# Three cross-attentions on eight cores: the first stage put in another order on every queue, key projections by weights of two heads, five key slots

## The chip, the cores and the metric

The kernel runs on the 8 cores of one Trainium2 chip, each with its own copy of the program and its own 128 rows of the result. The metric is the device time in microseconds (us) of the slowest core. A core has TensorE (PE; PEld is its weight load), VectorE (DVE), ScalarE (ACT), GpSimd (POOL) and SyncE (SP), which work through separate instruction queues and wait for one another by semaphores. Loads from device memory are issued from a queue and carried out by 16 DMA engines.

## The reference

x is [4, 256, 256], the context [4, 256, 256]. Three cross-attentions to the same context follow one another, the first gated, and then a feed-forward block:

```python
# gated: 16 heads of 16; a = layer norm of the CONTEXT
Q, K, V = x @ Wq.T, a @ Wk.T, a @ Wv.T
out = softmax(where(mask, Q K^T * 16**-0.5, -inf)) V
x = x + tanh(gate) * (out @ Wo.T)
# twice: 16 heads of 128; keys and values from the context as it is, and one bias key and value
for i in (1, 2):
    h = layer_norm(x)
    q, k, v = h @ wq + bq, ctx @ wk + bk, ctx @ wv + bv      # k, v with bias_k, bias_v appended
    x = x + softmax(q k^T / sqrt(128)) v @ wo + bo
h = layer_norm(x)
x = x + gelu(h @ w_fc1 + b_fc1) @ w_fc2 + b_fc2
```

## The kernel before

Each core holds 128 rows of x and the 256 rows of its batch's context. The heads of 128 go in pairs (p = 0 to 15 over the two layers) and their weights in quads of four heads (n = 0 to 7, 512 KB for each of wv, wk, wq and wo). Products that need more than one pass are made of three passes of fp32r: each operand X is split into XH, its rounded part, and XL, the rest (`three_passes`, lines 265 to 269). For wv and wk, ACT makes the H half (line 717) and POOL the L half (line 1081), in halves of 512 columns.

Keys and values depend on the context alone, so their projections are filler: items (V, n, tt), a quad's values for 128 rows of the context, and (K, p), a pair's keys, are listed by step in the tables GATED_FILL, END_FILL and STEP_FILL, and TensorE does them while another engine works on a softmax. ACT_HI and POOL_LO say at which step the weights' halves are split. The program of each engine is written out by hand; an engine does its instructions in the order in which they stand, and waits where one has to wait. Loads all stand on SP's queue: the opening's first, then a list ordered by step; a wv or wk load waits until the quad two before has been split, a wo half until DVE (line 918) and POOL (line 1089) have split the half before in the same raw buffer.

The opening: c_rows (context) gets statistics and a layer norm (c_n), is transposed, and scaled with columns of prm into anT, one half by ACT (line 693), one by DVE (line 966); xt is x transposed, Q0 its queries; k0H and k0L are the gated keys, two groups of heads (`gated_keys(0)`, `gated_keys(1)`), v0p the gated values (`gated_rows`, line 491). `gated_scores(k)` (line 517) makes the scores of pair k of eight, `gated_maxima` (line 953) adds the mask maskb and takes the maxima, ACT does the exponentials (line 726), DVE normalises (line 878), TensorE transposes (line 502). beta, the values' bias less that of the bias key, is worked out on POOL (line 1097), written to a buffer in device memory (beta_rows) and read back for all 128 partitions, a quad at a time. The deviation of every layer norm is a root on ACT, whose function table is loaded for it and loaded back (line 702); DVE takes the reciprocal (line 861). keep_warm (line 445) multiplies zeros.

Of the kernel before, what the change touches and what calls it, by code (L numbers as in the profile page):

```python
# [16 lines left out]
ACT = mybir.ActivationFunctionType  # L17
# [5 lines left out]
P = 128  # L23
# [7 lines left out]
EPS = 1e-5  # L31
# [16 lines left out]
QUADS = LAYERS * HEADS // QUAD  # L48
LQ = HEADS // QUAD
# [7 lines left out]
WARM_UP = 10  # L57
VSLOTS = 4
PT_SLOTS = 4
# [23 lines left out]
GATED_FILL = {1: [(V, 0, 0)], 2: [(V, 0, 1)], 3: [(K, 0)], 4: [(K, 1)], 5: [(V, 1, 0)], 6: [(V, 1, 1)], 7: [(K, 2)],  # L83
              8: [(K, 3)], 9: [(V, 2, 0)]}
END_FILL = [
    {"transposes": [], "values": [(V, 2, 1)], "output": [(V, 3, 0), (V, 3, 1)], "norm": [(K, 4)], "queries": [(K, 5)]},
# [4 lines left out]
    0: [(K, 6)], 1: [(K, 7)], 2: [(K, 8)], 3: [], 4: [(K, 9)], 5: [(V, 4, 0)], 6: [(V, 4, 1)], 7: [(V, 5, 0)],  # L91
# [44 lines left out]
def build_program(nc, x_rows, x_t, ctx_rows, ctx_t, mask_rows, cols, ident_in, w0q, w0k, w0v, w0o,  # L136
                  wv, wk, wq, wo, bv_rows, out_rows, w1, w2, out):
    with ExitStack() as ctx:
# [26 lines left out]
        ln_sd, ln_rstd = sb("ln_sd", [P, TT]), sb("ln_rstd", [P, TT])  # L165
        ctxH, ctxL = sb("ctxH", [P, KT, SEQ], F32R), sb("ctxL", [P, KT, SEQ], F32R)
# [19 lines left out]
        kH, kL = sb("kH", [P, VSLOTS, QUAD, KW], F32R), sb("kL", [P, VSLOTS, QUAD, KW], F32R)  # L186
# [36 lines left out]
        d_bv, d_rows_out = sem("d_bv"), sem("d_rows_out")  # L223
        d_wo = [sem(f"d_wo{h}") for h in range(2)]
# [10 lines left out]
        consts = sem("consts")  # L235
# [55 lines left out]

        def heads_bank(p, h):
# [15 lines left out]
        def _(sp):  # L308
# [11 lines left out]

            def load_beta(n):
# [65 lines left out]
        def _(pe):  # L387
# [72 lines left out]
            mm.then_inc(x_tr, 1)  # L460
            for tt in range(TT):
# [24 lines left out]
            def gated_rows():  # L486
                dst = a_ps
                pe.wait_ge(d_w0v, 16)
                for tt in range(TT):
                    for kt in range(KT):  # L490
                        mm = pe.matmul(dst[:, tt * HID:(tt + 1) * HID], anT[:, kt, tt * P:(tt + 1) * P],
                                       w0v_s[:, kt, :], start=kt == 0, stop=kt == KT - 1)
                mm.then_inc(v0_mm, 1)
# [710 lines left out]
```

## Time and profile before

| | us |
|---|---|
| median of 3 runs (lowest, highest) | 154.23 (153.26, 154.24) |
| the profiled execution | 154.91 |
| its longest span, core 2 (shortest, core 1) | 153.1 (147.8) |

| engine, core 2 | busy us | share of the span |
|---|---|---|
| PE | 142.2 | 93% |
| DVE | 103.5 | 68% |
| ACT | 101.8 | 67% |
| POOL | 74.1 | 48% |

The span goes from a core's first instruction to its last. A share is a mean over stages with different limits; the rows below show single stages. PEclk is the TensorE clock that was granted, as a share of 2.4 GHz. In a row of the timeline the bracket says how long the engine had been idle, and what it waited for. All rows are of core 2 unless they say otherwise.

### The profile page before, as it was taken

What the parts mean: (1) busy time and instruction counts of PE and PEld (TensorE: products, weight loads), DVE (VectorE), ACT (ScalarE), POOL (GpSimd) and SP (SyncE); (2) the same over time, 40 slices, a digit from 0 to 9 for tenths busy, and PEclk for the clock granted to TensorE, in tenths of its full rate; (3) what the DMA queues carried; (4) which work ended last, traced back from release to release, by engine and by line L of the source; (5) the groups of instructions that cost most, each with busy time, mean ns of one, the idle gap of its engine ahead of it and who ended that gap; (6) DMA issues with size and microseconds to landing.
All of it is one profiled execution on the core that took longest, in us unless ns stands there. A gap on an engine that the chain in (4) does not pass through costs nothing.

```text
span 153.1 us, 3307 instructions; the slowest of 8 cores (147.8 to 153.1 us)
## 1 busy us (share of the span) xinstructions
PE 142.2 (93%) x1094; PEld 128.9 (84%) x1094; DVE 103.5 (68%) x325; ACT 101.8 (67%) x276; POOL 74.1 (48%) x81
## 2 busy tenths in 40 slices
PE   7966699999999999999679999999999999999993
PEld 7843478868878999999669989999999999979992
DVE  1650938778657488867098893756998998853471
ACT  3552745998877579979646767565979667636550
POOL 3047584489352049838295990001977966300000
PEclk9999869999999999999999999999999999999999
DMA  4986998399829368993884996004769322000001
GB/s 148 162 293 159 206 196 273 46 138 333 266 75 348 151 174 161 104 322 89 283 289 105 269 311 172 4 0 158 317 63 222 141 64 69 9 0 0 4 0 34
DMA packets 8689, 23.58 MB, mean 154 GB/s; under 512 B 1104, under 2 KB 1488, under 8 KB 8416
## 3 DMA queue, kind: packets, MB, share of 16 engines
q1 hardware_dynamic: 8672, 23.36, 57.6%
q8 instruction: 9, 0.15, 0.4%
q14 instruction: 8, 0.07, 0.1%
HBM read 23.21 MB, written 0.15 MB: 153 GB/s over the span
## 4 chain that ended last, share of the span: by engine, by line
PE 55%; DMA 11%; ACT 10%; DVE 9%; issue 7%; POOL 5%; SPq 2%; ACTq 0%; DVEq 0%
DMA wo_raw<-wo 7%; PE ring L267 7%; PE ring L431 6%; PE ring L268 6%; PE ring L269 6%; PE a_ps L593 6%; ACT pr L726 5%; PE pt_ps L502 5%; DMA bv_s<-bv_rows 4%; DVE pr L878 4%; DVE s L953 3%; PE ring L675 2%; PE o_ps L267 2%; PE o_ps L269 2%; PE o_ps L268 2%
## 5 line engine op out<-in xcount | busy, mean ns | idle before, releaser
L1089 POOL TENSOR_TENSOR woL<-wo_raw,woH 128x512 fp32r<-128x512 f32 x15 | 19.3, 1284 | 30.0 <-DVE woH L918 30.0
L1081 POOL TENSOR_TENSOR wvL<-wv_raw,wvH 128x512 fp32r<-128x512 f32 x15 | 19.6, 1313 | 10.2 <-ACT wvH L717 10.2
L1081 POOL TENSOR_TENSOR wkL<-wk_raw,wkH 128x512 fp32r<-128x512 f32 x16 | 20.7, 1312 | 7.4 <-ACT wkH L717 7.3
L878 DVE TENSOR_SCALAR_CACHE_REDUCE pr<-pr,rs 128x256 f32<-128x256 f32 x48 | 21.1, 477 | 0.8
L267 PE MATMUL ring<-ctxH,wkH 128*128 128x256 f32 x64 | 19.0, 297 | 0.0
L734 ACT ACTIVATE pt<-pt_ps 128x512 f32<-128x512 f32 x24 | 14.3, 595 | 6.7 <-PE pt_ps L502 6.6
L502 PE MATMUL pt_ps<-ident,pr 128*128 128x128 f32 x96 | 15.5, 286 | 3.1 <-DVE pr L878 2.7
L726 ACT ACTIVATE pr<-sc,nb 128x257 f32<-128x257 f32 x32 | 14.9, 477 | 4.5 <-DVE nb L871 4.3
L269 PE MATMUL ring<-ctxH,wkL 128*128 128x256 f32 x64 | 17.9, 279 | 0.0
L268 PE MATMUL ring<-ctxL,wkH 128*128 128x256 f32 x64 | 17.9, 279 | 0.0
L431 PE MATMUL ring<-hT,wq_raw 128*128 128x128 f32 x128 | 16.9, 275 | 0.0
L502 PEld LDWEIGHTS pt_ps<-ident,pr 128*128 128x128 f32 x96 | 10.9, 144 | 6.4 <-DVE pr L878 5.7
L894 DVE SCALAR_TENSOR_TENSOR kL<-ring,kH 128x512 fp32r<-128x512 f32 x16 | 11.0, 689 | 7.5 <-ACT kH L741 7.5
L593 PE MATMUL a_ps<-pt,v 128*128 128x128 f32 x120 | 16.0, 276 | 0.0
L431 PEld LDWEIGHTS ring<-hT,wq_raw 128*128 128x128 f32 x128 | 15.7, 191 | 0.2
L761 ACT ACTIVATE aH<-a_ps,prm 128x128 fp32r<-128x128 f32 x30 | 9.4, 366 | 8.5 <-PE a_ps L593 8.4
L593 PEld LDWEIGHTS a_ps<-pt,v 128*128 128x128 f32 x120 | 14.7, 191 | 0.3 <-issue 0.2
L267 PE MATMUL ring<-wvH,ctxH 128*128 128x512 f32 x32 | 14.3, 448 | 0.0
L269 PE MATMUL ring<-wvH,ctxL 128*128 128x512 f32 x32 | 13.1, 408 | 0.0
L268 PE MATMUL ring<-wvL,ctxH 128*128 128x512 f32 x32 | 13.0, 405 | 0.0
L911 DVE SCALAR_TENSOR_TENSOR aL<-a_ps,prm,aH 128x128 fp32r<-128x128 f32 x30 | 9.1, 344 | 4.7 <-ACT aH L761 4.7
L887 DVE TENSOR_TENSOR v<-ring,beta 128x512 f32<-128x512 f32 x16 | 10.9, 685 | 2.0 <-PE ring L269 2.0
(129 smaller groups left out, 375.7 us busy)
## 6 DMA issues: line engine op xcount, KB each, us to landing
wv_raw<-wv SPq DMA_DIRECT2D x8, 512.0 KB, 7.8
wk_raw<-wk SPq DMA_DIRECT2D x8, 512.0 KB, 7.3
wq_raw<-wq SPq DMA_DIRECT2D x8, 512.0 KB, 7.2
wo_raw<-wo SPq DMA_DIRECT2D x16, 256.0 KB, 5.3
beta<-beta_rows SPq DMA_DIRECT2D x8, 256.0 KB, 7.8
w_s<-w SPq DMA_DIRECT2D x2, 1024.0 KB, 7.6
w0o_s<-w0o SPq DMA_DIRECT2D x1, 512.0 KB, 6.8
rows_b<-out_rows SPq DMA_DIRECT2D x1, 384.0 KB, 9.6
```

The lines of the kernel that those rows point to most:

```text
L267: pe.matmul(dst, lhs[0], rhs[0], start=first, stop=False)
L268: pe.matmul(dst, lhs[0], rhs[1], start=False, stop=False)
L269: return pe.matmul(dst, lhs[1], rhs[0], start=False, stop=last)
L431: mm = pe.matmul(dst[:, h * P:(h + 1) * P], wq_raw[:, n % 2, c:c + HD], hT[:, kt, :], start=kt == 0, stop=kt == KT - 1)
L502: mm = pe.transpose(pt_ps[:, c:c + P], pr[:, s % 2, h, tt * P:(tt + 1) * P], ident[:, :])
L593: mm = pe.matmul(heads_bank(p, h), v[:, n % VSLOTS, tt, hh * HD:(hh + 1) * HD], pt[:, (G0 + p) % PT_SLOTS, (h * TT + tt) * P:(h * TT + tt ...
L726: e = act.activation(pr[:, s % 2, h, 0:width], src[:, h, 0:width], ACT.Exp, bias=nb[:, s % 2, h:h + 1], scale=scale, accum_out=sm[:, s % 2 ...
L734: act.activation(pt[:, s % PT_SLOTS, :], pt_ps[:, :], ACT.Copy).then_inc(pt_cp, 1)
L878: t = dve.tensor_scalar(pr[:, s % 2, h, 0:SEQ], pr[:, s % 2, h, 0:SEQ], rs[:, s % 2, h:h + 1], None, ALU.mult, ALU.add, accum_out=told[:, ...
L894: dve.scalar_tensor_tensor(kL[:, n % VSLOTS, hh:hh + 2, 0:SEQ], ring_bank((K, p))[:, :].rearrange("p (h t) -> p h t", h=2), SCALE, as_f32( ...
L1081: pool.tensor_tensor(half(flat(lo[:, n % WSLOTS]), h), half(raw[:, n % 2, :], h), as_f32(half(flat(hi[:, n % WSLOTS]), h)), ALU.subtract). ...
L1089: pool.tensor_tensor(half(flat(woL[:, n % 2]), h), half(wo_raw[:, :], h), as_f32(half(flat(woH[:, n % 2]), h)), ALU.subtract).then_inc(wo_ ...
```

## The change

- SP's opening: w0k goes ahead of prm; mask and bv go to ACT's queue, bv in two loads on 32 partitions of 128 numbers; the wk loads of quads 0 and 1 are split into two of two heads each (256 KB in rows of 1 KB), quad 0's ahead of wv.
- A wk split takes the columns of two heads, and a key projection waits for its two heads' weights alone. K items come ahead of V items in the fill tables, and V0's split is all POOL's.
- TensorE: half the value rows, then the first scores, then the other half and the second gated keys; five zero products at the start and two after x, where there were ten.
- POOL: the mask comes first (two operations for three), then the key bias, then beta.
- beta_rows has eight copies, each read by 16 partitions.
- kH and kL have five slots (KSLOTS) of a quad each; VSLOTS stays 4.
- Layer norms 1 and 2: DVE adds EPS, POOL raises to -0.5; no root on ACT. The last layer norm keeps the root; its rows are scaled and transposed in two halves, and two zero products stand behind it for four.

```diff
-WARM_UP = 10
+WARM_UP = 5
+KSLOTS = 5
-GATED_FILL = {1: [(V, 0, 0)], 2: [(V, 0, 1)], 3: [(K, 0)], 4: [(K, 1)], 5: [(V, 1, 0)], 6: [(V, 1, 1)], 7: [(K, 2)],
+GATED_FILL = {0: [(K, 0)], 1: [(K, 1)], 2: [(V, 0, 0)], 3: [(V, 0, 1)], 4: [(K, 2)], 5: [(K, 3)], 6: [(V, 1, 0)],
...
-    0: [(K, 6)], 1: [(K, 7)], 2: [(K, 8)], 3: [], 4: [(K, 9)], 5: [(V, 4, 0)], 6: [(V, 4, 1)], 7: [(V, 5, 0)],
+    0: [(K, 8)], 1: [(K, 9)], 2: [(V, 3, 1)], 3: [], 4: [], 5: [(V, 4, 0)], 6: [(V, 4, 1)], 7: [(V, 5, 0)],
...
-ACT_HI = {-12: [(V, 0, 0), (V, 0, 1)], -10: [(K, 0, 0), (K, 0, 1)], -9: [(V, 1, 0)], -8: [(V, 1, 1)],
+SPLITS = {-12: [(K, 0, 0), (K, 0, 1)], -11: [(V, 0, 0), (V, 0, 1)], -10: [(K, 1, 0)], -9: [(K, 1, 1)],
...
+        beta_rows = nc.dram_tensor("beta_rows", (BCOPIES, QUADS, QW), F32).ap()
...
+                src = beta_rows[0, n]
+                sp.dma_start(beta[:, n % 2, :], bass.AP(tensor=src.tensor, offset=src.offset, ap=[
+                    [QUADS * QW, BCOPIES], [0, P // BCOPIES], [1, QW]])).then_inc(d_beta[n % 2], 16)
...
             gated_keys(0)
-            gated_rows()
+            gated_rows(0)
+            gated_scores(0)
+            gated_rows(1)
+            gated_keys(1)
+            pe.wait_ge(c_lo, 1)
...
-                pe.wait_ge(wk_lo[n % WSLOTS], split_count(n, 2))
+                pe.wait_ge(wk_lo[n % WSLOTS], split_count(n, p % 2 + 1))
...
             load_table(ACT.Sqrt, 0)
+            act.wait_ge(d_crows, 16)
+            act.dma_start(mask8[:, :], mask_rows).then_inc(d_mask, 16)
             norm_deviation(0)
             load_table(ACT.Exp, 1)
+            for i in range(2):
+                act.dma_start(bv_s[:, i, :], bass.AP(tensor=bv_rows.tensor, offset=bv_rows.offset + i * QW, ap=[
+                    [2 * QW, QUADS], [BW, QW // BW], [1, BW]])).then_inc(d_bv, 16)
...
-                load_table(ACT.Sqrt, 2 * l + 2)
-                norm_deviation(l + 1)
-                load_table(ACT.Exp, 2 * l + 3)
...
-            dve.wait_ge(wv_hi[0], 1)
-            dve.tensor_tensor(half(flat(wvL[:, 0]), 0), half(wv_raw[:, 0, :], 0), as_f32(half(flat(wvH[:, 0]), 0)),
-                              ALU.subtract).then_inc(wv_lo[0], 1)
...
+            def norm_power(i, tiles):
+                pool.wait_ge(ln_ve_in, i)
+                pool.tensor_tensor(ln_rstd[:, 0:tiles], ln_ve[:, 0:tiles], neg_half[:, 0:tiles],
+                                   ALU.pow).then_inc(ln_rs, 1)
...
-            norm_transposes(NORMS - 1)
-            keep_warm(4)
+            for kt in range(KT):
+                pe.wait_ge(ln_xn, TT + NORMS - 1 + kt)
+                pe.transpose((pt_ps, a_ps)[kt][:, 0:P], xn[:, kt * P:(kt + 1) * P], ident[:, :]).then_inc(ln_tr, 1)
+            keep_warm(2)
```

TensorE's order in the opening, from the queries Q0 on, before. The rows onto sc are gated scores, those of wvH and ctxH the first projection.

```order
L471 MATMUL ring<-xt,w0q_s 128x128 x4
L482 MATMUL ring<-anT,w0k_s 128x256 x2
L491 MATMUL a_ps<-w0v_s,anT 128x256 x4
L517 MATMUL sc<-k0H,q0mH 128x256 x2
L517 MATMUL sc<-k0L,q0mH 128x256 x2
L517 MATMUL sc<-k0H,q0mL 128x256 x2
L482 MATMUL ring<-anT,w0k_s 128x256 x2
L517 MATMUL sc<-k0H,q0mH 128x256 x2
L517 MATMUL sc<-k0L,q0mH 128x256 x2
L517 MATMUL sc<-k0H,q0mL 128x256 x2
L267 MATMUL ring<-wvH,ctxH 128x512
```

The same stretch of TensorE's order in the changed kernel:

```order
L485 MATMUL ring<-xt,w0q_s 128x128 x4
L496 MATMUL ring<-anT,w0k_s 128x256 x2
L503 MATMUL a_ps<-w0v_s,anT 128x256 x2
L529 MATMUL sc<-k0H,q0mH 128x256 x2
L529 MATMUL sc<-k0L,q0mH 128x256 x2
L529 MATMUL sc<-k0H,q0mL 128x256 x2
L503 MATMUL a_ps<-w0v_s,anT 128x256 x2
L496 MATMUL ring<-anT,w0k_s 128x256 x2
L265 MATMUL ring<-ctxH,wkH 128x256
```

The first scores stand between two halves of the value rows, and the first projection, now of keys, comes ahead of the second scores.

POOL's order in the opening before, from the clearing of v0p to the first weight splits (line 1081):

```order
L1095 MEMSET v0p 128x1024
L1097 TENSOR_TENSOR beta_s<-bv_s 8x512
L1100 CAST maskb<-mask 128x256
L1102 TENSOR_SCALAR maskb<-maskb 128x256
L1104 TENSOR_SCALAR maskb<-maskb 128x256
L1106 TENSOR_TENSOR kb_d<-prm 128x32
L1109 TENSOR_SCALAR kb_s<-kb_d 128x32
L1111 TENSOR_TENSOR kbL<-kb_s,kbH 128x32
L1081 TENSOR_TENSOR wvL<-wv_raw,wvH 128x512
```

POOL's order there in the changed kernel (its weight splits are line 1114):

```order
L1135 MEMSET v0p 128x1024
L1137 TENSOR_SCALAR maskb<-mask 128x256
L1139 TENSOR_SCALAR maskb<-maskb 128x256
L1141 TENSOR_TENSOR kb_d<-prm 128x32
L1144 TENSOR_SCALAR kb_s<-kb_d 128x32
L1146 TENSOR_TENSOR beta_s<-bv_s 32x128
L1114 TENSOR_TENSOR wkL<-wk_raw,wkH 128x2x256 x2
L1150 TENSOR_TENSOR kbL<-kb_s,kbH 128x32
L1114 TENSOR_TENSOR wvL<-wv_raw,wvH 128x512 x2
```

beta_s has moved behind mask and key bias, and stands just ahead of the first splits.

SP's loads of the opening before:

```order
L354 DMA c_rows<-ctx_rows 128x512
L355 DMA w0q_s<-w0q 128x512
L356 DMA x<-x_rows 128x256
L357 DMA prm<-cols 128x155
L358 DMA w0k_s<-w0k 128x512
L359 DMA mask<-mask_rows 128x256
L360 DMA bv_s<-bv_rows 8x1024
L361 DMA w0v_s<-w0v 128x512
L313 DMA wv_raw<-wv 128x1024
L319 DMA wk_raw<-wk 128x1024
L365 DMA beta_rows<-beta_s 8x512
```

SP's loads of the opening in the changed kernel:

```order
L365 DMA c_rows<-ctx_rows 128x512
L366 DMA w0q_s<-w0q 128x512
L367 DMA x<-x_rows 128x256
L368 DMA w0k_s<-w0k 128x512
L369 DMA prm<-cols 128x155
L370 DMA w0v_s<-w0v 128x512
L329 DMA wk_raw<-wk 128x2x256 x2
L320 DMA wv_raw<-wv 128x1024
L375 DMA beta_rows<-beta_s 32x8x128
```

prm has moved behind w0k, mask and bv_s are gone from this queue, and the keys' first weights are in two pieces ahead of wv.

## Rows read from the trace of the kernel before

**Rows 1.** Spans by core: us from first to last instruction, mean granted clock.
```profile
core 1: 147.8 us, clock 0.998
core 2: 153.1 us, clock 0.989
```

**Rows 2.** Busy time by stretch: length, then each engine's us (instructions), clock, DMA, GB/s.
```profile
15.00:25.00 10.00, 8.46 (x48) 6.52 (x50) 6.65 (x28) 6.31 (x19) 6.32 (x12) 0.83 0.97 209
25.00:75.00 50.00, 49.79 (x429) 44.66 (x428) 35.31 (x117) 40.73 (x111) 28.43 (x26) 1.00 0.72 189
75.00:80.00 5.00, 2.63 (x17) 2.14 (x16) 3.79 (x13) 2.51 (x7) 3.31 (x3) 1.00 0.88 320
```

**Rows 3.** Timeline of the opening: start us, duration us, engine, line, operation.
```profile
7.34 0.54 DVE L966 TENSOR_SCALAR anT<-pt_ps,prm 128x256 f32<-128x256 f32 x1 [0.98 <-DMA prm<-cols]
...
8.89 1.13 PE L482 MATMUL ring<-anT,w0k_s 128*128 128x256 f32 x4 [1.31 <-DMA w0k_s<-w0k]
...
9.80 1.26 POOL L1097 TENSOR_TENSOR beta_s<-bv_s 8x512 f32<-8x512 f32 x1 [7.38 <-DMA bv_s<-bv_rows]
...
10.20 1.99 PE L491 MATMUL a_ps<-w0v_s,anT 128*128 128x256 f32 x8 [0.18 <-DMA w0v_s<-w0v]
10.47 0.42 DVE L938 TENSOR_TENSOR k0L<-ring,k0H 128x256 fp32r<-128x256 f32 x1 [0.35 <-ACT k0H L698]
...
12.13 0.39 PE L517 MATMUL sc<-k0H,q0mH 32*128 32x256 f32 x2
...
12.66 0.86 POOL L1104 TENSOR_SCALAR maskb<-maskb 128x256 f32<-128x256 f32 x1
...
14.34 1.13 ACT L717 ACTIVATE wvH<-wv_raw 128x512 fp32r<-128x512 f32 x2
...
15.55 1.27 POOL L1081 TENSOR_TENSOR wvL<-wv_raw,wvH 128x512 fp32r<-128x512 f32 x1 [0.78 <-ACT wvH L717]
15.59 0.42 DVE L953 CUSTOM_DVE_ANT_0 s<-sc,maskb 128x256 f32<-128x256 f32 x1
...
16.42 0.38 PE L517 MATMUL sc<-k0H,q0mH 32*128 32x256 f32 x2 [2.61 <-DVE nb L953]
...
22.53 0.28 PE L517 MATMUL sc<-k0H,q0mL 32*128 32x256 f32 x2
```

**Rows 4.** Timeline: the wo load, and DVE's split that waits for it.
```profile
65.14 0.33 SPq L339 DMA_DIRECT2D wo_raw<-wo  x1
...
76.17 0.43 DVE L918 CAST woH<-wo_raw 128x512 fp32r<-128x512 f32 x1 [4.26 <-DMA wo_raw<-wo]
```

**Rows 5.** Busy time by stretch, under beta loads and behind them.
```profile
61.00:65.00 4.00, 4.00 (x37) 4.00 (x36) 3.42 (x13) 3.69 (x11) 3.55 (x5) 1.00 0.92 96
65.00:69.00 4.00, 4.00 (x38) 4.00 (x37) 2.71 (x8) 2.97 (x10) 1.37 (x3) 1.00 0.93 317
```

**Rows 6.** Loads: line, count, KB each, median us from issue to landing.
```profile
wo_raw<-wo SPq DMA_DIRECT2D x16, 256.0 KB, 5.3
...
w0k_s<-w0k SPq DMA_DIRECT2D x1, 256.0 KB, 6.3
```

**Rows 7.** The page's groups: busy us, mean ns, then idle time before them.
```profile
L878 DVE TENSOR_SCALAR_CACHE_REDUCE pr<-pr,rs 128x256 f32<-128x256 f32 x48 | 21.1, 477 | 0.8
```

**Rows 8.** The chain that ended last: three times the values of a pair.
```profile
113.53 0.89 PE a_ps L593 x8
...
117.18 0.89 PE a_ps L593 x8
...
122.25 0.89 PE a_ps L593 x8
```

**Rows 9.** Timeline: layer norm 1, and the last layer norm's scaling.
```profile
47.28 1.28 ACT L702 ACT_TABLE_LOAD   x1
...
47.50 0.41 DVE L864 TENSOR_SCALAR xn<-x,ln_mv,ln_rstd 128x256 f32<-128x256 f32 x1
...
48.22 0.38 PE L398 MATMUL pt_ps<-ident,xn 128*128 128x128 f32 x2
...
143.14 0.73 DVE L1048 TENSOR_SCALAR hT<-pt_ps,prm 128x128 f32<-128x128 f32 x2 [0.53 <-PE pt_ps L398]
```

More of the change, by code:

```diff
@@ L223, in build_program @@
         d_bv, d_rows_out = sem("d_bv"), sem("d_rows_out")
+        d_wk_pair = [[sem(f"d_wk{n}_pair{h}") for h in range(2)] for n in range(2)]
         d_wo = [sem(f"d_wo{h}") for h in range(2)]
@@ L484, in gated_keys, with gated_rows @@
                 mm.then_inc(k0_mm, 1)
-            def gated_rows():
-                dst = a_ps
+            def gated_rows(tt):
                 pe.wait_ge(d_w0v, 16)
[L489 to L492, printed above, removed]
+                for kt in range(KT):
+                    mm = pe.matmul(a_ps[:, tt * HID:(tt + 1) * HID], anT[:, kt, tt * P:(tt + 1) * P],
+                                   w0v_s[:, kt, :], start=kt == 0, stop=kt == KT - 1)
                 mm.then_inc(v0_mm, 1)
@@ L664, in _ @@
             keep_warm(9)
-            norm_transposes(NORMS - 1)
-            keep_warm(4)
+            for kt in range(KT):
+                pe.wait_ge(ln_xn, TT + NORMS - 1 + kt)
+                pe.transpose((pt_ps, a_ps)[kt][:, 0:P], xn[:, kt * P:(kt + 1) * P], ident[:, :]).then_inc(ln_tr, 1)
+            keep_warm(2)
             pe.wait_ge(d_w1, 16)
@@ L710, in splits_hi @@
             def splits_hi(step):
-                for kind, n, h in ACT_HI.get(step, []):
+                for kind, n, h in SPLITS.get(step, []):
                     raw, hi, loaded, done, used = {
                         V: (wv_raw, wvH, d_wv, wv_hi, v_mm), K: (wk_raw, wkH, d_wk, wk_hi, k_mm)}[kind]
-                    act.wait_ge(loaded[n % 2], 16 * (n // 2 + 1))
+                    if kind == V:
+                        act.wait_ge(loaded[n % 2], 16 * (n // 2 + 1))
+                    elif n < 2:
+                        act.wait_ge(d_wk_pair[n][h], 16)
+                    else:
+                        act.wait_ge(loaded[n % 2], 16 * (n // 2))
                     if n >= WSLOTS:
-                        act.wait_ge(used, 2 * (n - WSLOTS) + 2)
-                    act.activation(half(flat(hi[:, n % WSLOTS]), h), half(raw[:, n % 2, :], h),
+                        act.wait_ge(used, 2 * (n - WSLOTS) + (2 if kind == V else h + 1))
+                    act.activation(weight_half(kind, hi[:, n % WSLOTS], h),
+                                   weight_half(kind, quad_view(raw[:, n % 2, :]), h),
                                    ACT.Copy).then_inc(done[n % WSLOTS], 1)
@@ L960, in _ @@
             dve.memset(eps[:, :], EPS).then_inc(consts, 1)
-            norm(0, [c_rows[:, t, :] for t in range(TT)], [c_n[:, t, :] for t in range(TT)], 0)
+            dve.wait_ge(d_crows, 16)
+            norm_stats([c_rows[:, t, :] for t in range(TT)], 0)
+            dve.wait_ge(ln_dev, 1)
+            dve.reciprocal(ln_rstd[:, :], ln_sd[:, :]).then_inc(ln_rs, 1)
+            norm_scale(0, [c_rows[:, t, :] for t in range(TT)], [c_n[:, t, :] for t in range(TT)])
             dve.wait_ge(x_tr, 1)
@@ L1042, in _ @@
             dve.wait_ge(o_mm, LAYERS * LP)
-            norm(NORMS - 1, [o_ps[:, 0:HID]], [xn[:, :]], TT + LAYERS)
-            dve.wait_ge(ln_tr, NORMS)
+            norm_stats([o_ps[:, 0:HID]], TT + LAYERS)
+            dve.wait_ge(ln_dev, 2)
+            dve.reciprocal(ln_rstd[:, 0:1], ln_sd[:, 0:1]).then_inc(ln_rs, 1)
+            dve.wait_ge(ln_rs, NORMS)
+            for kt in range(KT):
+                c = slice(kt * P, (kt + 1) * P)
+                dve.tensor_scalar(xn[:, c], o_ps[:, c], ln_mv[:, 0, 0:1], ln_rstd[:, 0:1],
+                                  ALU.subtract, ALU.mult).then_inc(ln_xn, 1)
             c = C_LN + (NORMS - 1) * 2 * KT
             for kt in range(KT):
-                dve.tensor_scalar(hT[:, kt, :], pt_ps[:, kt * P:(kt + 1) * P],
+                dve.wait_ge(ln_tr, NORMS + kt)
+                dve.tensor_scalar(hT[:, kt, :], (pt_ps, a_ps)[kt][:, 0:P],
                                   prm[:, c + kt:c + kt + 1], prm[:, c + KT + kt:c + KT + kt + 1],
@@ L1076, in splits_lo @@
             def splits_lo(step):
-                for kind, n, h in POOL_LO.get(step, []):
+                for kind, n, h in SPLITS.get(step, []):
                     raw, hi, lo, ready, done = {
@@ L1116, in _ @@
                     pool.wait_ge(kb_lo, 1)
-                    for n in range(VSLOTS):
+                    for n in range(KSLOTS):
                         key_bias(n)
+            norm_power(1, 1)
             pool.wait_ge(d_rows, 16)
```

130 lines of the change are left out of this document (68 added, 62 removed).

## Prediction, before the changed kernel ran

> **What bounds the kernel now.** I read the spans by core first. Core 2 is the slowest with 153.1 us, core 1 the fastest with 147.8, with the same program [rows 1]. The profiled run took 154.91 us, so 1.8 lie outside the span; it stands 0.68 above the median of 154.23. Then the busy time by stretch [rows 2]: from 25 to 75 us TensorE is busy 49.79 of 50, and from 75 to 80 only 2.63 of 5. Where it is always busy the time is the sum of its work, so three things can shorten the kernel: the opening before 25 us, the hole at 75, and the tail behind the last attention output.
>
> The rows of the opening in order of time [rows 3] show a chain through POOL. It stands until 9.80 for bv_s, makes beta_s (1.26), then the mask, ready at 12.66 + 0.86 = 13.5, and then the scaled key bias, for which ACT waits ahead of its first weight split at 14.34. DVE has its half of that split ahead of the first maxima, which start at 15.59, although their scores ran at 12.1 already. TensorE sleeps 2.6 us, takes scores 1 at 16.42 and then the first projections; the scores of the third pair end at 22.53 + 0.28 = 22.8. In 15 to 25 us the granted clock is 0.83 in the mean, so it was at the 1.2 level of its two (1.2 and 2.4 GHz) for part of it: about 0.17 x 10 = 1.7 us lost [rows 2].
>
> The hole at 75 is a load: the wo half issued at 65.14 is first read at 76.17. DVE stands 4.3 us for it, and the normalising that TensorE wants is behind it in DVE's order [rows 4]. Two beta loads were ahead of it in the queue. From 61 to 65 the DMA engines were 0.92 busy and moved 96 GB/s, from 65 to 69 at 0.93 they moved 317 [rows 5]. A beta load reads one row of 2 KB for all 128 partitions.
>
> **The change, part by part.** *Opening.* Both halves of anT need prm, which goes behind w0k in SP's queue. Before, prm landed at 7.34 and w0k at 8.89 [rows 3]. These are the bounds for prm now; mask and bv_s have left this queue, so I take 8.5. Before, the chain from prm to k0L's end took 10.47 + 0.42 - 7.34 = 3.5 us; the gate's tanh, which stood in it on ACT, has moved back, so k0L ends a little sooner than 8.5 + 3.5, at 11.8. Scores 0 then run from about 11.9 to 12.5, where they ran from 12.1 to 12.8: no gain yet, as the later prm eats what putting half the value rows behind the scores gives. The shorter warm-up gives nothing: the opening waits for context and prm.
>
> *The mask.* It is now POOL's first work and needs neither bv_s nor prm; two operations of the three remain, and it is ready before 12.5. So the first maxima start at 12.5 and not at 15.6, 3.1 us sooner. ACT issues the mask and two bv loads while it waits for statistics or prm: nothing. No row shows a load on ACT's queue. The bv loads go out at about 6.5, behind the Exp table. Bounds: landed by 10, or, served behind SP's whole opening (2.3 MB), at 13.5. I take 10: 3.5 us behind the issue, where w0k had 6.3 with far more ahead of it in its own queue [rows 6]. The Trainium skill (DMA: Bandwidth & Descriptors, Queues, rings and completion order) states that each DMA engine takes turns between the rings of SP and ACT, packet by packet. By that rule the early bound holds and the sum is the same; by the late one it is 0.8 worse, the third rival.
>
> *Key pairs.* K0's first projection waits for 256 KB, not for a quad's 512. w0v had landed at 10.20 [rows 3]; the pair follows with 256 KB at some 317 GB/s, at 11.0. ACT's split (1.13 for two halves) and POOL's (1.27 each) give the first half at 13.0, the second at 14.3, and V0 at about 17.1. POOL takes over the half of V0 that was DVE's: 1.3 more there, covered, as V0 is wanted only at 18.6. TensorE: after scores 0 half the value rows and the second gated keys, 0.9 each, to 14.3; K0 to 15.7 (an item is 1.4, the difference of 5.07 and 3.65 in the steps of [rows 8]); scores 1 to 16.3; K1 to 17.7. Maxima 1 end at 17.0; the exponentials, behind V0's split on ACT, end at 15.8; normalising (two of 0.48 and the reciprocal, 1.1 [rows 7]) ends at 18.1. Transposes to 18.6, V0's first rows to 20.0, scores 2 to 20.7. That is 2.1 us before 22.8, with three items of projection done where there were two, 1.4 more. Together **-3.5**.
>
> *The clock.* TensorE slept 1.3 and 2.6 us in the opening, by the new order about 1.0 twice. Whether the stretch at 1.2 GHz stays can't be read off: 0 to 1.7 of the 3.5 are given back. I take half: **+0.85**.
>
> *Norms 1 and 2.* ACT loses four table loads of 1.28 [rows 9]; TensorE ran projection items meanwhile. Without that cover a pair costs 2.6. POOL's pow replaces root and reciprocal; it has no row, and by size it is nearest to POOL's short operations. In norm 1 it stands in POOL's order behind six halves of 1.3 us (K3, V3, K4), which puts it some 0.8 behind the sum of squares; of this 0.3 are in hand, since xn ended at 47.9 and the transposes began at 48.22 [rows 9]. Bounds 0 and 1.0: **+0.5**. In norm 2 POOL has nothing else to do: nothing. The fifth key slot costs nothing: K8 and K9 come two and three steps sooner, V3's second half takes K8's step.
>
> *Beta.* Eight copies, 16 KB apart, are read by 16 partitions each. Bounds: nothing changes, or the hole goes wholly, -2.4. The factor of three between the stretches of [rows 5] says that something is to be won by spreading; but the slowest of eight cores counts, and another may have its own hole. I take **-1.4**. Writing the copies is 128 KB once: nothing.
>
> *Tail.* Four of eight warming passes ahead of w1 go, and xn's halves go through one by one. The second half of hT ended at 143.14 + 0.73 = 143.9 [rows 9], with w1 just after it. Bounds 0 and -0.5: **-0.4**.
>
> Sum: -3.5 + 0.85 + 0.5 - 1.4 - 0.4 = -3.95. Against the profiled run 154.91 - 3.95 = 150.96; against the median **150.3**.
>
> **The rivals.** *All comes through*: no slow clock, no hole: -3.5 + 0.5 - 2.4 - 0.4 = -5.8, 148.4. For it speaks core 1, whose mean clock stayed at 0.998; against it core 2, the slowest, with 0.989 [rows 1].
>
> *The copies don't spread the reads.* The hole stays: 150.3 + 1.4 = 151.7. For it: the copies lie at one pitch. Against it: eight rows are not one. A rule of the Trainium skill points the same way (DMA: Bandwidth & Descriptors, Latency and other measured facts): rows pitched at large powers of two can be slow together, which it shows from 512 KiB of pitch on.
>
> *The opening stays where it was.* bv_s lands at 13.5 and POOL, which has the splits behind beta_s, starts K0's at 13.9; V0 is ready at 19.3 and scores 2 end at 21.5, 0.8 later. With the slow clock's 1.7 and the hole in place: -3.5 + 0.8 + 1.7 + 0.5 - 0.4 = -0.9, so 153.3.
>
> *Slower: the wo loads of steps 3 and 4.* Step 4 loses its projection item, step 3 had none, and a step without one lasts 117.18 - 113.53 = 3.65 us, with one 122.25 - 117.18 = 5.07 [rows 8]. A wo half has one raw buffer, used every second step: landing 5.3 in the median [rows 6], DVE 0.43, POOL 1.3, 7.0 of the 7.3 there are. With a landing of 11.0, as at 65.14, each costs 12.7 - 7.3 = 5.4. Two in a row, the old hole among them: -2.65 + 0.5 - 0.4 + 10.8 - 2.4 = +5.9, so 160.1. It decides from landings of about 9 us on.
>
> **How the numbers follow.** The forecast gets 0.36, all through 0.24, no spreading 0.17, the opening unchanged 0.14, wo slower 0.09. The forecast alone has 149.2 to 151.4. To leave out no more than 2 in 10 the range takes in 148.4 with its bounds and 153.3: 147.3 to 153.4; what stays out is the slow case and the rims. A measurement of this kernel tells about 1% from no change, 152.7 to 155.8: faster 0.77, same 0.14, slower 0.09.
>
> **What would show it.** First maxima near 12.5; K0 projected near 14.3, ahead of any V; scores 2 ending near 20.7; a clock above 0.83 in 15 to 25; a wait under 1 us at norm 1, behind POOL's pow; no wait over 1 us for woH between 60 and 80; more than 200 GB/s under beta loads. The prediction is wrong if prm lands after 9, if bv_s holds POOL past 12, or if woH is waited for at the steps without a projection.

## The result, and the profile after

The changed kernel takes 159.16 us in the median (157.64 to 162.94), the kernel before in the same session 153.86 (153.10 to 155.72): a ratio of 1.0329, 95% interval 1.0284 to 1.0374. It is slower; 150.3 was forecast. Ratios, here and below, are of the fast executions alone (one counts as slow where the four cores of a die ran longer at a lower clock, or where it lies over 1.5% above the fastest of its kernel), so they can differ a little from the ratio of the medians. The profiled execution took 161.57 us, 2.4 over its median. The cores of it:

```profile
core 1: 159.8 us, clock 0.977
core 2: 150.4 us, clock 1.000
...
core 5: 156.5 us, clock 0.989
...
core 7: 150.5 us, clock 1.000
```

The spread is the first thing to read: 150.4 to 159.8 us, where it was 147.8 to 153.1 [rows 1], and the two cores at full clock are the two short ones. Busy time by stretch (us, busy time of TensorE with its instructions, granted clock, DMA share, GB/s), core 1 and then core 2:

```profile
core 1: us, PE busy (x), PEclk, DMA share, GB/s
15.00:20.00 5.00, 4.46 (x35) 1.00 0.76 170
20.00:25.00 5.00, 4.97 (x44) 1.00 0.92 213
25.00:30.00 5.00, 2.69 (x29) 0.96 0.98 287
30.00:36.00 6.00, 4.12 (x17) 0.50 0.72 219
...
core 2: us, PE busy (x), PEclk, DMA share, GB/s
...
25.00:30.00 5.00, 3.58 (x30) 1.00 0.91 323
30.00:36.00 6.00, 6.00 (x57) 1.00 0.59 177
```

The stretch of 15 to 25, at 0.83 before [rows 2], is now at 1.00. But there is a new hole at 25 to 30, and on core 1 six microseconds at the lower clock level behind it. TensorE's timeline (start, duration, what it is, in brackets the idle time before it and what ended that) shows what it stood for:

```profile
27.42 0.27 PE L529 MATMUL sc<-k0H,q0mL 32*128 32x256 f32 x2
31.88 1.22 PE L553 MATMUL o_ps<-w0o_s,a 128*128 128x256 f32 x2 [4.19 <-DMA w0o_s<-w0o]
33.61 0.56 PE L265 MATMUL ring<-ctxH,wkH 128*128 128x256 f32 x1
34.18 0.41 PE L267 MATMUL ring<-ctxH,wkL 128*128 128x256 f32 x1
```

It is the first gated output, waiting for w0o. On the eight cores this wait is 1.15 to 4.19 us; before, none had one. On core 1 the matmuls behind it take 0.41 where they take 0.28 at full clock. Only cores 2 and 7, with 1.42 and 1.15, kept the full clock from 30 to 36. SyncE's issues on core 1 show why w0o is late, and POOL's row what SyncE stood for:

```profile
13.35 0.34 SPq L375 DMA_DIRECT2D beta_rows<-beta_s  x1
13.73 1.20 SPq L329 DMA_DIRECT2D wk_raw<-wk  x2
15.84 0.71 SPq L338 DMA_DIRECT2D beta<-beta_rows  x1
16.59 0.52 SPq L320 DMA_DIRECT2D wv_raw<-wv  x1
17.16 0.62 SPq L338 DMA_DIRECT2D beta<-beta_rows  x1
17.82 2.02 SPq L383 DMA_DIRECT2D w0o_s<-w0o  x1
```

```profile
12.87 0.45 POOL L1146 TENSOR_TENSOR beta_s<-bv_s 32x128 f32<-32x128 f32 x1 [0.98 <-DMA bv_s<-bv_rows]
```

w0o is issued at 17.82 (before, at 11.79 on core 2) and lands 14.0 us later, where it took 6.8. Ahead of it stand the wait for beta_done, which bv_s ends at 12.87, the wait for the written rows, and two beta loads. Norm 1, on core 1 (POOL, VectorE, TensorE):

```profile
51.39 2.54 POOL L1114 TENSOR_TENSOR wkL<-wk_raw,wkH 128x512 fp32r<-128x512 f32 x2
53.88 0.57 POOL L1128 TENSOR_TENSOR ln_rstd<-ln_ve,neg_half 128x1 f32<-128x1 f32 x1
```

```profile
54.48 0.41 DVE L889 TENSOR_SCALAR xn<-x,ln_mv,ln_rstd 128x256 f32<-128x256 f32 x1 [1.94 <-POOL ln_rstd L1128]
...
90.27 0.43 DVE L943 CAST woH<-wo_raw 128x512 fp32r<-128x512 f32 x1 [2.77 <-DMA wo_raw<-wo]
```

```profile
54.95 0.44 PE L411 MATMUL pt_ps<-ident,xn 128*128 128x128 f32 x2 [1.16 <-DVE xn L889]
```

The power stands behind POOL's key split, and TensorE waits 1.16. The hole of [rows 4] at 75 is gone, but wo halves are waited for at steps 6 and 12: 2.77 and 1.26 on core 1, 1.92 on core 5, none on cores 2, 4 and 7.

A balance for core 1: 4.19 for w0o; 2.1 for the products behind it at half clock, as from the first gated output to xn of norm 1 it took 22.6 us, and on core 2 at full clock 20.5 (the rest of the low stretch is the wait itself); 1.16 at norm 1; and TensorE's waits behind the two wo halves, 1.83 and 1.58. They make 10.9. Without them its span would be 148.9.

### The profile page after: what moved, and what is told of

Read it like the earlier page. It is cut to its first block, busy times and chain, and to the rows that moved or that the text cites. A ratio compares the mean times of both kernels' runs of the same rounds, so it can differ in the third digit from the quotient of the medians.

```text
span 159.8 us, 3283 instructions; the slowest of 8 cores (150.4 to 159.8 us)
## 1 busy us (share of the span) xinstructions
PE 142.8 (89%) x1084; PEld 128.6 (80%) x1084; DVE 102.9 (64%) x325; ACT 95.9 (60%) x266; POOL 73.7 (46%) x84
## 4 chain that ended last, share of the span: by engine, by line
PE 46%; DMA 22%; DVE 10%; POOL 8%; issue 7%; ACT 4%; SPq 1%; ACTq 0%; DVEq 0%; POOLq 0%
DMA w0o_s<-w0o 9%; PE ring L444 6%; DMA wo_raw<-wo 5%; PE a_ps L607 5%; PE ring L265 5%; PE ring L267 5%; PE ring L266 5%; DMA mask<-mask_rows 4%; PE pt_ps L514 4%; POOL wkL L1114 3%; DVE pr L903 3%; POOL wvL L1114 3%; ACT pr L748 3%; PE ring L691 2%; DVE nb L896 2%
## 5 line engine op out<-in xcount | busy, mean ns | idle before, releaser
L1114 POOL TENSOR_TENSOR wvL<-wv_raw,wvH 128x512 fp32r<-128x512 f32 x16 | 20.7, 1306 | 12.3 <-ACT wvH L738 12.3
L1114 POOL TENSOR_TENSOR wkL<-wk_raw,wkH 128x512 fp32r<-128x512 f32 x16 | 20.5, 1294 | 10.3 <-ACT wkH L738 10.3
L756 ACT ACTIVATE pt<-pt_ps 128x512 f32<-128x512 f32 x24 | 14.2, 592 | 10.4 <-PE pt_ps L514 10.3
L265 PE MATMUL ring<-ctxH,wkH 128*128 128x256 f32 x64 | 19.7, 307 | 0.5 <-POOL wkL L1114 0.5
L267 PE MATMUL ring<-ctxH,wkL 128*128 128x256 f32 x64 | 18.4, 287 | 0.0
L266 PE MATMUL ring<-ctxL,wkH 128*128 128x256 f32 x64 | 18.4, 287 | 0.0
L444 PEld LDWEIGHTS ring<-hT,wq_raw 128*128 128x128 f32 x128 | 15.8, 191 | 2.0 <-DVE qL L928 1.8
L763 ACT ACTIVATE kH<-ring 128x512 fp32r<-128x512 f32 x16 | 9.5, 596 | 9.6 <-PE ring L267 9.6
L265 PE MATMUL ring<-wvH,ctxH 128*128 128x512 f32 x32 | 13.8, 431 | 0.3 <-DVE k0L L963 0.3
L265 PEld LDWEIGHTS ring<-ctxH,wkH 128*128 128x128 f32 x64 | 12.6, 197 | 1.1 <-issue 0.9
L266 PEld LDWEIGHTS ring<-ctxL,wkH 128*128 128x128 f32 x64 | 12.6, 198 | 0.0
```

The source lines that it names most:

```text
L265: pe.matmul(dst, lhs[0], rhs[0], start=first, stop=False)
L266: pe.matmul(dst, lhs[0], rhs[1], start=False, stop=False)
L267: return pe.matmul(dst, lhs[1], rhs[0], start=False, stop=last)
L444: mm = pe.matmul(dst[:, h * P:(h + 1) * P], wq_raw[:, n % 2, c:c + HD], hT[:, kt, :], start=kt == 0, stop=kt == KT - 1)
L756: act.activation(pt[:, s % PT_SLOTS, :], pt_ps[:, :], ACT.Copy).then_inc(pt_cp, 1)
L1114: pool.tensor_tensor(weight_half(kind, lo[:, n % WSLOTS], h), weight_half(kind, quad_view(raw[:, n % 2, :]), h), as_f32(weight_half(kind, ...
```

## Experiments

Ratios are to the kernel before on the same chip, with 95% intervals. "Norm 1 to norm 2" is the time between VectorE's two xn, 48.0 us before on cores without a hole and 46.8 after.

**w0o forward.**

```
             load_wv(0)
+            sp.dma_start(flat(w0o_s[:, :, :]), w0o).then_inc(d_w0o, 16)
             sp.wait_ge(beta_done, 1)
...
             load_beta(1)
-            sp.dma_start(flat(w0o_s[:, :, :]), w0o).then_inc(d_w0o, 16)
```

> The changed kernel with one line moved: the load of w0o goes out ahead of the wait for beta_done, right behind the first value quad. Theory A (w0o's place in SP's queue is the loss): TensorE's wait at the first gated output (1.2 to 4.2 us on the eight cores) is gone, the granted clock is 1.00 from 30 to 36 us on every core, and no wo half is waited for over 1 us. The least disturbed cores of the changed kernel had a span of 150.4 with a wait of 1.4; without it 149.0, some 150.8 in all. Theory B (the wo halves of the later steps are the loss, as the slower rival had it): the wait goes, but the waits for wo_raw of 1.9 to 2.8 us near 81 to 91 us stay on some cores, and the time stays at 155 or above.

156.8 us, 1.0104 (1.0016 to 1.0191). The wait is gone and the clock is 1.00 from 30 to 36. But only 2.2% came back: wo halves were waited for by 2.1 to 3.4 us at step 6 on five cores, and the opening became later. Core 5, POOL and TensorE:

```profile
14.82 0.44 POOL L1146 TENSOR_TENSOR beta_s<-bv_s 32x128 f32<-32x128 f32 x1 [2.92 <-DMA bv_s<-bv_rows]
```

```profile
16.63 0.36 PE L265 MATMUL ring<-ctxH,wkH 128*128 128x256 f32 x1 [2.51 <-POOL wkL L1114]
```

512 KB more in SyncE's queue moved bv_s, which is on ScalarE's queue, to 12.9 to 14.8: these small loads do not pass SyncE's backlog. So w0o's place costs, and it isn't all.

**w0o last in the kernel before**: there the same line goes behind `load_beta(1)`.

> The kernel before with one line moved: the load of w0o goes behind the second beta load, as in the changed kernel. Theory A: it lands about 14 us behind an issue near 15, so near 29 to 30; TensorE waits for it 1 to 3 us at the first gated output, on some cores the clock falls behind that wait, and the time is 2 to 5 us above before. Theory B: the queue of the kernel before has no pairs and no copies ahead of it, the load lands before 26, and the time is that of before within 1%.

154.15 us, 0.9969 (0.993 to 1.0009). Three cores wait, for 0.29 to 1.35. It is issued at 14.0 to 15.8 and lands 10.3 to 12.0 later. So w0o's place alone costs nothing; theory A in its plain form fell. In the changed kernel SyncE comes to it 2 to 3 us later, and it takes longer to land.

**TensorE busy while it waits.**

```
 if g == 0:
+    if g == 0:
+        for _ in range(18):
+            pe.matmul(o_ps[:, 0:P], zero[:, :], zero[:, :], start=True, stop=True)
     pe.wait_ge(d_w0o, 16)
```

> The changed kernel with w0o's load left late; TensorE multiplies 18 blocks of zeros (about 0.21 us each, 3.8 in all) into the bank that the first gated output then overwrites, ahead of its wait for w0o. If TensorE's sleep is what brings the slow clock: the granted clock is 1.00 from 30 to 36 us on every core, cores with a wait of 3.5 or more lose nothing else, those with a shorter one are up to 2.6 us later there; the slow cores win back 1.5 to 3 us, and the time is 154 to 157. If the loads or the moment bring it: the clock falls as before, and the time is 159 or more.

160.83 us, 1.0371 (1.0289 to 1.0452). Core 0, the stretch and TensorE's rows:

```profile
30.00:36.00 6.00, 6.00 (x62) 1.00 0.70 228
```

```profile
27.95 4.29 PE L553 MATMUL o_ps<-zero 128*128 128x128 f32 x36
32.21 0.70 PE L556 MATMUL o_ps<-w0o_s,a 128*128 128x256 f32 x2
```

From 25 to 36 us the clock was 1.00 on all eight cores, so it is TensorE's standing still that brings the low level. From the first gated output to xn of norm 1 it took 20.5 us where core 1 of the changed kernel took 22.6. The time fell no further, since the products took 4.29 us on every core, the two short ones too, and wo waits came on top. The clock's part is shown, the time of 154 to 157 was missed.

**The power ahead of the split's second half** (with w0o forward): POOL takes `norm_power(1, 1)` between (K, 4, 0) and (K, 4, 1).

> As the run with w0o moved forward, and POOL takes the power of norm 1 ahead of the second half of its fifth key split, not behind it. If norm 1's wait is POOL's order: the power starts within 0.2 us of the variance (it came 1.3 late), TensorE's wait ahead of norm 1's transposes falls from 1.15 to about 0, and the time is 0.8 to 1.2 us under the run with w0o alone. If the half that now comes later is wanted at once, or the 0.57 us of the power itself are the wait: at most 0.3 us are won.

155.79 us, 1.0105 (1.0029 to 1.0181): nothing against the run without. xn starts 1.2 us sooner and takes three times as long. Core 0, POOL and VectorE:

```profile
47.77 0.57 POOL L1130 TENSOR_TENSOR ln_rstd<-ln_ve,neg_half 128x1 f32<-128x1 f32 x1
48.29 1.28 POOL L1116 TENSOR_TENSOR wkL<-wk_raw,wkH 128x512 fp32r<-128x512 f32 x1
```

```profile
48.37 1.35 DVE L889 TENSOR_SCALAR xn<-x,ln_mv,ln_rstd 128x256 f32<-128x256 f32 x1 [0.68 <-POOL ln_rstd L1130]
```

xn lies under POOL's split and takes 1.35 us instead of 0.41.

**bv_s sooner** (on top of the last), once on SyncE's queue ahead of w0v, once as ScalarE's first issues.

> The changed kernel with w0o moved forward and the power of norm 1 ahead of the split, and now the two bv loads back on SP's queue ahead of w0v. Theory A (on ACT's queue bv_s lands behind what SP has queued; POOL's beta_s and with it the first key split wait for it): bv_s lands by 10 us where it came at 13.2 to 14.5, POOL's first key split starts when ACT's half is there, at about 11.9, so TensorE's K0 starts near 14 on every core (14.7 to 16.6 before), scores 2 end 1 to 2 us sooner, SP gets past its wait near 11.5; the time falls by 1 to 2 us against the run with w0o and the power alone (155.8). Theory B (32 KB in 512-byte pieces are slow on any queue): bv_s lands near 13 again, w0v and the keys come later, and nothing is won or 1 us lost.

> As the run with w0o and the power moved, and ACT issues the mask and the two bv loads as its first work, without waiting for the context. If bv_s lands a fixed 7 to 8 us behind its issue because of SP's backlog: it is there near 9 to 11 now, K0 starts near 14 to 14.5, and 1 to 2 us are won, as with bv on SP's queue; the context lands up to 0.5 us later. If the small pieces are served behind all that SP queued, whenever they were issued: bv_s still lands at 13 or later and nothing is won.

POOL made beta_s at 9.4 to 10.7 and at 8.7 to 10.3, without a wait for bv_s; K0 started at 13.1 to 14.6 and 14.2 to 15.2, not 15.1 to 16.3, and scores 2 came 1.5 and 0.9 us sooner in the mean. The mechanism held. The times did not follow: 156.63, 1.0083 (1.0023 to 1.0142), and 155.80, 1.0106 (0.9983 to 1.0228), as every core over 151.5 us waited at step 6 or 12 for wo. In the first of the two, cores 5 and 7 also stood 1.2 us at the first gated output, for ScalarE this time, and fell to 0.80 and 0.72 from 30 to 36: a wait no longer than those that left cores 2 and 7 of the changed kernel at full clock. When the changed kernel was timed again (below), its core 6 stood 3.04 for w0o and stayed at 1.00. So the length of the wait alone does not decide whether the clock falls, and what else does was not found.

**The sixth beta load and w2, w1 later.** `BETA_AT` 5: 3 becomes 5; w2 and w1 go from steps 5 and 7 to 7.5 and 9.5.

> As the run with w0o and the power moved; the sixth beta load goes out at step 5, not 3, and w2 and w1 at steps 7.5 and 9.5, not 5 and 7. If the wo halves of steps 6 and 7 (waits of 1.2 to 3.4 us near 82 to 88 us on half the cores) land late because of the beta load and w2's 1 MB ahead of them in SP's queue: the waits fall under 1 us on every core, norm 1 to norm 2 takes 47.0 to 48 us on every core (46.9 to 51 now), and the time falls by 2 to 3 us, to 153 to 154. If the queue's order isn't the cause (the eight cores load at once and share the memory): waits of 1 to 3 us stay at steps 5 to 8, and less than 1 us is won.

159.39 us, 1.0364 (1.0292 to 1.0436). The waits at step 6 went (norm 1 to norm 2 at 47.7 on six cores), and at steps 12 and 13 waits of 4.5 to 6.4 took their place, with the megabyte of w1 now ahead of those wo halves. The queue's order decides which wo half is late, and moving a load moves the hole.

**One beta row in place of eight copies** (on w0o forward and the power): `BCOPIES` 8 becomes 1.

> As the run with w0o and the power moved, with one copy of the beta rows in place of eight: 128 partitions read one row again. If the copies spread the reads: from 57 to 80 us the beta loads run at some 100 GB/s per full share where they ran at 150 to 220, more cores wait for a wo half, by 2 to 4 us near 70 to 90, and the time is 1 to 3 us above 155.8. If eight copies change nothing: the same waits within a measurement, 155 to 157.

154.34 us, 1.0022 (0.9979 to 1.0065), 0.8% under the run with eight. The copies, in the forecast a gain of 1.4 us, were a loss: norm 1 to norm 2 took 47.7 us on seven cores, 47.6 to 51.0 with copies. In the kernel before, the copies alone:

> The kernel before with eight copies of the beta rows 16 KB apart, each read by 16 partitions, and nothing else. If the copies spread the reads: the waits for wo halves at step 4 (up to 4.3 us on the slowest core) shrink to under 1 us, and the time falls by 1 to 2.4 us. If not: the hole stays, and the time is that of before within 1%, or up to 1% above for the larger write ahead of the first beta load.

154.22 us, 1.0014 (0.9968 to 1.006). The hole spread: 1.0 to 2.4 us at step 4 on seven cores, where it was 0.6 to 4.3 on six. Nothing won, and nothing lost: there w0o stands ahead of the beta loads.

**The changed kernel with one row, and nothing else:**

> The changed kernel with one copy of the beta rows and nothing else moved: bv on ACT's queue, w0o last. If the eight copies are part of what makes w0o late (two beta loads lie ahead of it): TensorE's wait for w0o falls from 1.2 to 4.2 us by 1 to 2 us on every core, and the waits for wo at steps 6 and 12 go as well: 155 to 157. If the copies matter only in the steps of the layers: the wait for w0o stays, and the time is 157 to 158.5.

152.81 us, 0.9975 (0.9935 to 1.0014). This one number turned back takes away the whole loss, though w0o is still last and bv still on ScalarE's queue. Core 5, SyncE's row and how long w0o took to land:

```profile
16.48 1.78 SPq L383 DMA_DIRECT2D w0o_s<-w0o  x1
```

```profile
DMA to landing us min/median/max: 10.6/10.6/10.6
```

On the eight cores it is issued at 16.0 to 17.3 and lands 9.3 to 11.5 later, by 28.2; no core waits for it, and none waits over 1.4 us for a wo half. One row also shrinks the write ahead of the loads, from 128 KB to 16: the first beta load goes out 1.6 us behind it, where it was 2.1 to 2.5. In the mean of the cores w0o is issued 1.2 us sooner and then lands 2.4 sooner behind its issue, so the larger part is not the write.

**bv alone put back on SyncE's queue, copies and w0o as changed:**

> The changed kernel with the bv loads alone put back on SP's queue; w0o stays behind both beta loads. Theory A1 (root: bv_s comes late on ACT's queue; SP stands on beta_done until 13.3, and w0o, last in the queue, pays for it): SP gets past its wait near 11, w0o lands 2 to 3 us sooner, near 25 to 28, TensorE's wait for it is 0 to 1.5 us on all cores, the clock stays at 1.00 from 30 to 36 us on nearly all, and the time is 153.5 to 156. Theory A2 (w0o's place alone is the cause, however early SP comes to it): the wait stays at 1.2 us or more on all cores, since the first gated output comes sooner as well, and the time is 157 or above.

156.52 us, 1.0163 (1.0079 to 1.0246). SyncE passes its wait 3.4 us sooner, but beta's first load, which waits for the written copies, only 1.5 us sooner; w0o lands 9.9 to 13.5 behind its issue, and seven cores wait 0.9 to 3.6 us. Between the two theories: a late bv was a part, not the root.

**Why eight copies cost.** All put right (w0o forward, bv on SyncE's queue, the power between the halves and the second half behind xn) with one row, eight copies, sixteen, and eight 18 KB apart:

```
+                    if (kind, n, h) == (K, 4, 1):
+                        norm_power(1, 1)
+                        pool.wait_ge(ln_xn, TT + 1)
```

> The changed kernel with four things put right: w0o's load ahead of the wait for beta_done, the bv loads on SP's queue ahead of w0v, one copy of the beta rows, and POOL's power of norm 1 between the halves of the fifth key split, the second of which waits until DVE has made xn. Sum by the runs so far: xn of norm 1 starts near 46.6 (with bv on SP's queue) and takes 0.41 us and not 1.35, so TensorE does not wait for it; norm 1 to norm 2 46.9 us, norm 2 to norm 3 43.5, and 8.7 to the end: a span of 147 to 149 on every core, 149 to 151 in all, 2 to 3.5% under before. If another load becomes late instead (wo at steps 6 or 12): 152 to 154 on the slowest core.

> The same with eight copies of the beta rows, as in the changed kernel. If the copies cost more than they bring, as 155.8 with eight against 154.3 with one said: wo halves are waited for by 1 to 3 us at step 6 on half the cores, and the time is 1 to 2 us above the run with one row. If that was chance: the two are within 0.5%.

> The kernel with all four things put right but with sixteen copies of the beta rows, each read by 8 partitions (one row gave 151.7, eight copies 156.6). If a load in eight parts loads the sixteen DMA engines unevenly and the next load waits for the slowest of them: sixteen parts load them evenly, and the time is near 151.7, wo halves waited for under 1 us at steps 6 and 12. If the copies are slow because of where they lie in memory (one pitch of 16 KB): sixteen are as slow or slower, 156 or more.

> The same with eight copies 18 KB apart in place of 16. If the pitch of 16 KB makes the copies slow: 152 or less. If the eight parts themselves do, or eight copies give nothing over one: 155 to 157.

> The kernel with all four things put right and one row, timed again beside the others on one chip: 151 to 152.5, 1 to 2.5% under before.

One row: 151.73, 0.9843 (0.9747 to 0.9939), and again 151.75, 0.9872 (0.9819 to 0.9925): 1.3 to 1.6% under the kernel before. Eight copies beside it: 156.6, 1.0135 (1.0022 to 1.0248). Sixteen: 151.56, 0.9892 (0.9832 to 0.9953). Eight 18 KB apart: 152.19, 0.9892 (0.9845 to 0.9939). The power's cure held too. Core 3 with one row, VectorE and POOL:

```profile
47.27 0.41 DVE L889 TENSOR_SCALAR xn<-x,ln_mv,ln_rstd 128x256 f32<-128x256 f32 x1 [0.68 <-POOL ln_rstd L1131]
```

```profile
47.76 1.29 POOL L1117 TENSOR_TENSOR wkL<-wk_raw,wkH 128x512 fp32r<-128x512 f32 x1 [0.53 <-DVE xn L889]
```

The seventh beta load has little behind it in the queue. Half-microsecond stretches (length, clock, DMA share, GB/s) behind most of the wo half that was issued just ahead of it show it nearly by itself: the changed kernel (eight copies, core 2), one row (core 5), sixteen (core 2), and eight 18 KB apart (core 2).

```profile
91.86:92.36 0.50, 1.00 0.47 160
92.36:92.86 0.50, 1.00 0.51 188
92.86:93.36 0.50, 1.00 0.46 156
```

```profile
89.97:90.47 0.50, 1.00 0.67 115
90.47:90.97 0.50, 1.00 1.38 57
```

```profile
89.48:89.98 0.50, 1.00 0.94 152
89.98:90.48 0.50, 1.00 0.84 168
90.48:90.98 0.50, 1.00 0.32 82
```

```profile
89.63:90.13 0.50, 1.00 0.54 201
90.13:90.63 0.50, 1.00 0.49 188
```

With eight copies the share stays near a half, at either pitch. With sixteen and with one row it varies from 0.32 to 1.38 (over 1 where packets of one engine overlap in time), so the share alone does not settle how many engines work. The packets of the whole execution do, here of core 2 with eight copies and with sixteen:

```profile
DMA packets 9745, 23.69 MB, mean 158 GB/s; under 512 B 1088, under 2 KB 2816, under 8 KB 9472
DMA packets 10065, 23.82 MB, mean 160 GB/s; under 512 B 1152, under 2 KB 3136, under 8 KB 9792
```

Eight copies have 64 fewer packets under 512 bytes than sixteen or one row (1152 too), eight for each of the eight beta loads; in the kernel before they take away the same 64 (1104 to 1040). The traces also keep the landing of each part of a load: a beta load has sixteen with one row or sixteen copies, and eight with eight copies at either pitch, beside one count about 1 us behind the issue. So a load in eight parts runs on half of the engines, each with twice the bytes. The Trainium skill (DMA: Bandwidth & Descriptors, Why a DMA increments its semaphore by 16 and not by 1) states just this: the number of engines is the largest up to 16 that divides the slowest dimension of both access patterns. The eight landings of each load agree.

What stands behind such a load in the queue has half of its parts on the loaded engines, and w0o shows it. On core 5 of the changed kernel eight of its sixteen parts land from 24.0 to 24.8 us and the other eight from 30.2 to 31.0; on core 1 eleven are in by 26.5 and the last five come from 29.4 to 31.8. With one row all sixteen land from 23.5 to 27.1 on core 5. With eight copies and w0o ahead of the beta loads (all else put right) they land within 2.5 us of one another on every core. That the wo halves at steps 6 and 12 are late in the same way is argued from this, not seen.

The copies did spread the reads: the last 128 packets of 2 KB before the seventh beta load had landed took 0.09 to 0.13 us each in the mean of a core in the changed kernel, and 0.11 to 0.33 with one row and all put right. On half of the engines that brought nothing: from the first of these packets to the last it was 1.8 to 2.6 us, and 1.7 to 3.1 with one row.

**The pitch in the changed kernel**, beside the changed kernel itself:

> The changed kernel with the eight copies 18 KB apart in place of 16 and nothing else; bv stays on ACT's queue, w0o last. If the pitch of the eight copies is what made the changed kernel slow: TensorE waits under 1 us for w0o on every core, the clock stays at 1.00 from 30 to 36 us, wo halves are waited for under 1.5 us, and the time is 152 to 154, as with one row (152.8). If it is the eight parts: the wait of 1.2 to 4.2 us stays, and the time is 157 to 160.

> The changed kernel as it stands, timed beside the run with 18 KB on one chip: 158 to 160, 3 to 4% above before, with TensorE's wait for w0o of 1 to 4 us.

158.29, 1.0168 (1.0079 to 1.0257), against 160.49, 1.0387 (1.0295 to 1.048). Norm 1 to norm 2 is clean on seven cores (46.7 to 46.9), but w0o is still waited for by 1.2 to 3.8 us on seven. So the pitch makes up a part, some 2%. With eight parts w0o stays late even so: on every core twelve of its sixteen parts are in by 27.0, but the last two come at 27.5 to 31.9, where with one row all sixteen were in by 28.3. Sixteen copies were not run in the changed kernel itself. Why 18 KB did as well as one row where w0o was forward, but not here, and what makes 16 KB slower than 18, stays open; the rows above are one load of one core each, too little to tell.

## Why the prediction was wrong, point by point

- **Beta, -1.4.** The step that failed, in its sign too. It took "something is to be won by spreading" from the factor of three in [rows 5], bounded it by nothing and -2.4, and left out a loss. The spreading itself came, as the packets were quicker, but on half of the engines. One row in place of eight gives 1.0329 to 0.9975, some 5.4 us, of which w0o's wait with the clock behind it is the greater part on core 1 (4.19 and 2.1). Writing the copies, put at nothing, holds the first beta load back by some 0.7. The rival that the copies don't spread had the place but only 1.4 us as its price. It named a pitch rule of the Trainium skill and not the rule on the number of engines; the access pattern of eight parts stood in the diff.
- **w0o, not in the sum.** The sum counted prm, bv, the pairs and beta as moved on SyncE's queue; that w0o went behind the wait for beta_done and two beta loads, and is wanted at the first gated output, was passed over. By itself it costs nothing in the kernel before (0.9969); with the slow beta loads ahead of it, it costs 1.15 to 4.19 us and the clock.
- **Opening, -3.5.** On core 1 prm landed at 8.47 (8.5 forecast), first maxima stood at 12.41 (12.5): right. bv_s came at 12.87, not 10, though its loads were issued at 4.89 and 6.05 and not at 6.5, so the third rival's bound held, and K0 started at 14.69, not 14.3. From there to the end of scores 2 it took 7.2 us, not 6.4: an item there lasts 1.6, not 1.4, and transposes and V0 waited 0.27 each on core 2. Scores 2 end at 21.9, 0.9 before the 22.8 of [rows 3], with one item of 1.4 more: -2.3.
- **Clock, +0.85.** In 15 to 25 nothing was given back: 1.00 on every core. The loss came at 30 to 36, from a wait that the forecast did not have: about 2.1 us on core 1.
- **Norms.** Norm 1 is a mis-sized term: the mechanism (POOL's order) was right, 1.15 us on every core and not 0.5; the power itself takes 0.57. Norm 2: no wait, as said.
- **Tail, -0.4.** From the last statistics to w1's first matmul 2.67 us on core 1 after, 2.98 on core 2 before: -0.3.
- **wo.** The slower rival (160.1) is the nearest in time, but not in place: it saw wo waits of 5.4 at steps 3 and 4, and there are none. They are at 6 and 12, and the larger loss is w0o's. Of the signs that it named, bv_s held POOL past 12, norm 1's wait was over 1 us, and the beta load above moved 156 to 188 GB/s, not over 200.

With the four faults mended the kernel takes 151.7, 1.3 to 1.6% under before: about half of the 3.95 us that the sum promised, without the copies' 1.4 and with a smaller gain in the opening.

## What to carry to other kernels

When a load is moved, list every load behind its new place with the instruction that first reads it, also those the change doesn't mention. When an access pattern gets a new outer dimension, look at how many engines it then runs on: eight rows were slower than one, sixteen were not, with all else put right. And a hole at one load of a full queue moves to the next when a load is moved, so look at every core and the whole queue before counting it as won.

## What was not expected of the hardware

- A load in eight parts ran on 8 of the 16 DMA engines (eight landings for each beta load, a share of 0.46 to 0.54), and a load of 512 KB behind two such loads landed in two groups, 24.0 to 24.8 and 30.2 to 31.0 on core 5.
- Small loads on ScalarE's queue came late with SyncE's backlog: bv_s came at 12.4 to 13.4, and with 512 KB more in SyncE's queue at 12.9 to 14.8. The Trainium skill (DMA: Bandwidth & Descriptors, Queues, rings and completion order) has each engine take turns between the two rings. The forecast read from it an early landing; these runs do not show one.
- VectorE's xn took 1.35 us beside POOL's split and 0.41 without it; it ended 0.15 behind the split. The Trainium skill (Trainium Architecture — The Big Picture, What this means for kernel authors) states that these two engines share a port pair under an exclusive lock, which agrees.
